# A two-layer graph network: the last h2 tile behind the next half-head's z, maxima and row spreading in mid half-head, second rows through TensorE, eight-chunk last counting step

## What was changed

- TensorE does the sixth h2 tile of a half-head behind the six z tiles of the next one, before the first h tile; the last one of each half of the nodes is done behind the loop. The first pair of half-heads of the second half of the nodes is written ahead of the loop too. Before the denominator TensorE waits until the last h tile has been read.
- VectorE takes the maxima of half-head `u + 2` in step 6, not in step 13; those of half-head 2 are taken in step 1 of half-head 1, those of half-head 3 in step 13 of it. The rows are spread in step 7 of half-head `u`, for half-head `u + 2`, not at the start of the half-head before their use.
- Half-head 1's rows are made by TensorE (`to_row` into bank 1, once before the last z products of half-head 0 and once between its first two z tiles) and copied by ScalarE; the turning of the second mask moves one z tile back. Half-head 0's first terms read the rows in PSUM; ScalarE's copies come behind them.
- In half-head 0 the third W1 tile is split in step 6, not in step 7, and the zeroing of the six h2 banks comes behind step 6's other work. In half-head 1 the weights are made in steps 4 to 11. The second W2 tile is split in step 7, not in step 1.
- In the count, TensorE waits for each chunk by itself, and the last step of the last group takes eight chunks for each bank instead of four. VectorE's semaphore increments come before the count, not behind it; ScalarE's early Exp no longer waits for the root.

```diff
@@ -292,15 +292,18 @@
             sp.dma_start(ab_rows[par][:], ab_dram[par].partition_broadcast(P)).then_inc(m_abr[par], 16)
 
         W1_AT = {0: 0, 1: 1, 7: 2, 8: 3, 9: 4, 10: 5}
-        W2_AT = {0: 0, 1: 1, 9: 2, 10: 3, 11: 4, 12: 5}
+        W2_AT = {0: 0, 7: 1, 9: 2, 10: 3, 11: 4, 12: 5}
         P_AT = {2: 0, 3: 1, 4: 2, 5: 3, 8: 4, 9: 5, 10: 6, 11: 7}
-        USUAL = (W1_AT, W2_AT, P_AT, 12, 13)
-
-        FIRST = ({7: 2, 8: 3, 9: 4, 10: 5}, {7: 0, 8: 1, 9: 2, 10: 3, 11: 4, 12: 5},
-                 {6: 0, 7: 1, 8: 2, 9: 3, 10: 4, 11: 5, 12: 6, 13: 7}, 14, 15)
+        USUAL = (W1_AT, W2_AT, P_AT, 12, 13, 6, 7)
+
+        FIRST = ({6: 2, 8: 3, 9: 4, 10: 5}, {7: 0, 8: 1, 9: 2, 10: 3, 11: 4, 12: 5},
+                 {6: 0, 7: 1, 8: 2, 9: 3, 10: 4, 11: 5, 12: 6, 13: 7}, 14, 15, None, None)
+        SECOND = (W1_AT, W2_AT, {4: 0, 5: 1, 6: 2, 7: 3, 8: 4, 9: 5, 10: 6, 11: 7}, 12, 13, 13, 13)
 
         def plan(u):
-            return FIRST if isinstance(u, int) and u == 0 else USUAL
+            if isinstance(u, int) and u < 2:
+                return (FIRST, SECOND)[u]
+            return USUAL
 
         def load_w1(sp, u, at, j, i):
 
@@ -321,7 +324,7 @@
             at = counter(sp, u0)
             for j in range(2):
                 u = reg(sp, u0 + j)
-                w1_at, w2_at, p_at, sum_at, last = plan(u)
+                w1_at, w2_at, p_at, sum_at, last, max_at, spread_at = plan(u)
                 if isinstance(u, int) and u == 0:
                     sp.wait_ge(m_top, DT + S)
                     sp.dma_start(as_row[:], logit_rows[1:2, :].to_broadcast([P, N])).then_inc(m_as, 16)
@@ -329,7 +332,8 @@
                         load_w1(sp, u, at, j, i)
                     sp.wait_ge(m_mkept, DT)
                     sp.dma_start(mask_dram[0], mask[:]).then_inc(s_mst, 16)
-                spread(sp, reg(sp, u + 1), (j + 1) % 2)
+                if isinstance(u, int) and u == 1:
+                    spread(sp, 2, 0)
                 if isinstance(u, int) and u == 0:
                     sp.wait_ge(s_mk2, DT)
                     sp.dma_start(mask_dram[1], mask1).then_inc(s_mst, 16)
@@ -340,6 +344,8 @@
                         load_w1(sp, u, at, j, w1_at[t])
                     if t in w2_at:
                         load_w2(sp, u, at, j, w2_at[t])
+                    if t == spread_at:
+                        spread(sp, reg(sp, u + 2), j)
 
         @block.sync
         def _(sp):
@@ -356,11 +362,12 @@
                     sp.dma_start(wv[:, k, :], W1n[:, k, h, :]).then_inc(s_w[k], 16)
             sp.dma_start(b1r, env["b1"].rearrange("(c p) -> c p", p=P)).then_inc(s_b1, 16)
 
-            for s in (m_abr[1], *m_w1, *m_w2, m_store, m_as):
+            for s in (*m_w1, *m_w2, m_store, m_as):
                 sp.sem_inc(s, S)
-            for s in (m_abs, m_abr[0]):
+            for s in m_abr:
                 sp.sem_inc(s, 16 + S)
-            sp.sem_inc(m_mask, 32 + S)
+            for s in (m_mask, m_abs):
+                sp.sem_inc(s, 32 + S)
             sp.wait_ge(s_v, 2 * KT * H)
             for i in range(2):
                 sp.dma_start(w2r[:, i, :], W2v[:, i, :]).then_inc(m_w2[i], 16)
@@ -585,21 +592,30 @@
         def exponent_terms(dve, at, j, s, par, hv, first=False):
 
 
-            if first and s == 0:
-                dve.wait_ge(m_fkept, 1)
+            rows = [ab_rows[par][:, a, :] for a in range(2)]
+            second = isinstance(hv, int) and hv == 1
+            if first:
+                if s == 0:
+                    rows = [bank[1], bank[0]]
+                    dve.wait_ge(m_first, 1)
+                else:
+                    dve.wait_ge(m_fkept, 2)
+            elif second:
+                if s == 0:
+                    dve.wait_ge(m_fkept, 4)
             elif s == 0:
                 dve.wait_ge(m_abr[par], at(j, 8, 8 if par else 16))
             ring = 3 if first else 2
             if s >= ring or not first:
                 dve.wait_ge(m_p, at(j, NT, s + 1 - ring))
-            dve.tensor_scalar(slot(ta, s, first), ab_rows[par][:, 0, :], lc[:, s, bass.ds(hv, 1)], 0.0, ALU.add, ALU.min)
+            dve.tensor_scalar(slot(ta, s, first), rows[0], lc[:, s, bass.ds(hv, 1)], 0.0, ALU.add, ALU.min)
             if s >= ring or not first:
                 dve.wait_ge(m_pl, at(j, NT, s + 1 - ring))
             if not first:
                 dve.wait_ge(m_sum, at(j, NT - 1, 0 if s < 2 else max(1, s - 2)))
-            if first and s == 0:
-                dve.wait_ge(m_fkept, 2)
-            dve.tensor_scalar(slot(tb, s, first), ab_rows[par][:, 1, :], lc02[:, s, bass.ds(hv, 1)], 0.0, ALU.add,
+            elif s == 0:
+                dve.wait_ge(m_first, 2)
+            dve.tensor_scalar(slot(tb, s, first), rows[1], lc02[:, s, bass.ds(hv, 1)], 0.0, ALU.add,
                               ALU.min).then_inc(m_terms, 1)
 
         def exponent(dve, at, j, s, first=False):
@@ -727,8 +743,6 @@
                             if n + 1 < KT:
                                 z_scaled(dve, at, j, n + 1, ps[:, n + 1, :])
                             z_low(dve, at, j, n)
-                        for n in range(KT):
-                            dve.memset(ps[:, n, :], 0.0).then_inc(m_zero, 1)
                     if t == 0:
                         dve.wait_ge(m_den, at(j, 1, 1))
 
@@ -772,18 +786,24 @@
                         w2_low(dve, at, j, w2_at[t])
                     if t == sum_at + 1:
                         sum_low(dve, at, j + 1, par)
-                    if t == last:
+                    if first and t == KT:
+                        for n in range(KT):
+                            dve.wait_ge(m_zt, n + 1 + S)
+                            dve.memset(ps[:, n, :], 0.0).then_inc(m_zero, 1)
+                    if isinstance(u, int) and u == 1 and t == 1:
+                        maxima(dve, 2, 0)
+                    if t == max_at:
                         maxima(dve, reg(dve, u0 + (j + 2)), j)
 
         @block.vector
         def _(dve):
-            count_edges(dve)
             for s in (m_top, m_small, m_ab, m_terms, m_expo, m_p, m_pl, m_deneps, m_rden, m_zt, m_zl, m_w1l,
                       m_w2l, m_neg, m_elu, m_hl, m_keep, m_zero, m_b1):
                 dve.sem_inc(s, S)
 
             dve.sem_inc(m_sum, NT - 1 + S)
             dve.sem_inc(m_sumlow, 1 + S)
+            count_edges(dve)
             first_weights(dve)
             for half in range(2):
                 if half == 0:
@@ -890,8 +910,7 @@
             act.activation(lc[:].rearrange("p t c -> p (t c)"), columns, ACT.Copy).then_inc(s_lc, 1)
             act.activation(lc02[:].rearrange("p t c -> p (t c)"), columns, ACT.Copy, scale=SLOPE).then_inc(s_lc, 1)
             act.activation(b1c[:], ps[:, 6, P:P + H * KT], ACT.Copy).then_inc(s_lc, 1)
-            act.wait_ge(s_root, 1)
-            act.activation(stat[:, 4, :], stat[:, 4, :], ACT.Exp)
+            act.activation(rden[:, HALF - 1:HALF], ident[:, 0:1], ACT.Exp)
 
         def exponential(act, at, j, s, first=False):
             act.wait_ge(m_expo, at(j, NT, s + 1))
@@ -952,8 +971,8 @@
             for t in range(DT):
                 act.wait_ge(m_top, t + 1 + S)
                 act.activation(mask[:, t, :], ps[:, t, :].bitcast(BF16), ACT.Copy).then_inc(m_mkept, 1)
+            act.wait_ge(m_terms, 1 + S)
             for a in range(2):
-                act.wait_ge(m_first, a + 1)
                 act.activation(ab_rows[0][:, a, :], bank[1 - a], ACT.Copy).then_inc(m_fkept, 1)
             for s in range(NT + 2):
                 if s < NT:
@@ -963,6 +982,10 @@
                 if s >= 2:
                     act.wait_ge(s_addhi, s - 1)
                     act.activation(near[:, s - 2, HALF:N], ct[:, s - 2, HALF:N], ACT.Sign).then_inc(s_near2, 1)
+            for a in range(2):
+                act.wait_ge(m_first, a + 3)
+                act.activation(ab_rows[1][:, a, :], bank[1], ACT.Copy).then_inc(m_fkept, 1)
+
             def keep_second_mask(t):
                 act.wait_ge(s_mp2, t + 1)
                 act.activation(mask1[:, t, :], bank[1].bitcast(BF16), ACT.Copy, scale=-FAR, bias=FAR)\
@@ -1051,9 +1074,9 @@
                         mm.then_inc(s_lrp, 1)
 
         def count_products(pe, g):
-            steps = [(0, 1), *((j,) for j in range(2, CG - 4)), tuple(range(CG - 4, CG))]
+            last = 4 if g < NG - 1 else RING
+            steps = [(0, 1), *((j,) for j in range(2, CG - last)), tuple(range(CG - last, CG))]
             for step in steps:
-                hots_ready(pe, g * CG + step[-1])
                 for b in range(NT):
                     if step[0] == 0 and g >= 1:
                         pe.wait_ge(s_low, NT * (g - 1) + b + 1)
@@ -1063,6 +1086,8 @@
                             pe.wait_ge(s_lr, b - 5)
                     for j in step:
                         c = g * CG + j
+                        if b == 0:
+                            hots_ready(pe, c)
```

(38 more changed lines are left out.)

## The program it belongs to

```python
def gat_layer(x, W, a_s, a_d, b, edge_index, concat):     # layer one: 8 heads of 768, layer two: 1 head
    h = (x @ W).reshape(n, H, C)
    alpha_s = jnp.einsum('nhc,hc->nh', h, a_s)
    alpha_d = jnp.einsum('nhc,hc->nh', h, a_d)
    e = jax.nn.leaky_relu(alpha_s[src] + alpha_d[dst], 0.2)
    m = jax.ops.segment_max(e, dst, num_segments=n)
    e = jnp.exp(e - m[dst])
    alpha = e / (jax.ops.segment_sum(e, dst, num_segments=n)[dst] + 1e-16)
    out = jax.ops.segment_sum(h[src] * alpha[:, :, None], dst, num_segments=n)
    out = out.reshape(n, H * C) if concat else out.mean(axis=1)
    return out + b

h = jnp.maximum(_layernorm(x), 0.0)                        # x is 1024 x 768, 16384 edges
h = jax.nn.elu(gat_layer(h, W1, a_src1, a_dst1, b1, edge_index, True))
x = x + gat_layer(h, W2, a_src2, a_dst2, b2, edge_index, True)
h = jnp.maximum(_layernorm(x), 0.0)
x = x + convolution(h, edge_index)                         # symmetric normalised graph convolution
```

## The kernel as it stood

| what | value |
| --- | --- |
| measured time, median (lowest to highest) | 1906.89 us (1905.44 to 1907.26) |
| profiled execution: its time, its span | 1904.31 us, 1902.5 us |
| mean granted TensorE clock, share of full speed | 0.972 |
| PE (TensorE matmuls) busy in the span | 1764.5 us, 93% |
| DVE (VectorE) busy in the span | 1470.5 us, 77% |
| ACT (ScalarE) busy in the span | 766.8 us, 40% |
| stretch 160 to 260 us (end of counting, first maxima): PE, DVE busy | 93.95, 67.78 us of 100 |
| stretch 260 to 360 us (half-head 0): PE, DVE busy; granted clock | 84.41, 84.11 us of 100; 0.90 |
| stretch 560 to 760 us (half-heads in the loop): PE, DVE busy; granted clock | 197.51, 159.36 us of 200; 1.00 |
| stretch 760 to 960 us (half-heads in the loop): PE, DVE busy; granted clock | 197.31, 157.09 us of 200; 1.00 |

### One profiled run, no edit

The page is one execution under the profiler, slowest core; times in us unless marked ns, Lnnn a source line. Parts: engine busy times, 40 slices in busy tenths (PEclk is TensorE's granted clock), DMA queues, the critical chain, the costliest instruction groups (busy, mean ns, idle before and its releaser), DMA issues. The chain is left out here.

```text
span 1902.5 us, 25245 instructions
## 1 busy us (share of the span) xinstructions
PE 1764.5 (93%) x8688; PEld 1184.2 (62%) x8688; DVE 1470.5 (77%) x2532; ACT 766.8 (40%) x1174; POOL 74.2 (4%) x59
## 2 busy tenths in 40 slices
PE   7999978999999999999989999999999999186889
PEld 3444434757767576675848567685766758186449
DVE  8988678877877787787778778777877877879841
ACT  4676044433535344353434434353443535125120
POOL 0000000000000000000000000000000000622300
PEclk9999989999999999999999999999999999688899
DMA  7452022222332323322232332222233222310001
GB/s 260 135 156 72 26 67 83 67 94 72 98 103 59 90 62 97 98 75 94 66 112 67 95 90 81 102 59 90 64 95 95 85 95 64 133 34 1 30 29 67
DMA packets 131351, 159.86 MB, mean 84 GB/s; under 512 B 23144, under 2 KB 98712, under 8 KB 128416
## 3 DMA queue, kind: packets, MB, share of 16 engines
q1 hardware_dynamic: 130192, 155.21, 26.4%
q10 hardware_dynamic: 1040, 3.15, 0.4%
HBM read 151.41 MB, written 6.92 MB: 83 GB/s over the span
## 5 line engine op out<-in xcount | busy, mean ns | idle before, releaser
L1156 PE MATMUL ps<-p_high,xh 128*128 128x512 f16 x720 | 273.1, 379 | 4.8 <-DVE work L650 3.5
L1156 PE MATMUL ps<-p_low,xh 128*128 128x512 f16 x720 | 272.9, 379 | 3.0 <-issue 3.0
L1156 PE MATMUL ps<-p_high,xl 128*128 128x512 f16 x720 | 272.9, 379 | 0.0
L1176 PE MATMUL ps<-z_high,w_high 128*128 128x512 f32 x576 | 231.0, 401 | 20.9 <-DVE z_low L654 14.0
L1066 PE MATMUL ps<-dst_hot,src_hot 128*128 128x512 f16 x1024 | 222.9, 381 | 12.3 <-DVE dst_hot L499 12.3
L1176 PE MATMUL ps<-z_low,w_high 128*128 128x512 f32 x576 | 225.7, 392 | 0.0
L1176 PE MATMUL ps<-z_high,w_low 128*128 128x512 f32 x576 | 225.6, 392 | 0.0
L1066 PEld LDWEIGHTS ps<-dst_hot,src_hot 128*128 128x128 f16 x1024 | 100.3, 98 | 134.4 <-issue 14.0
L918 ACT ACTIVATE z_high<-work 128x512 fp32r<-128x512 f32 x96 | 60.4, 630 | 234.1 <-DVE work L650 234.1
L1191 PE MATMUL ps<-w_high,h_high 128*128 128x512 f32 (+1 forms) x768 | 149.2, 336 | 0.3 <-DVE w_low L663 0.3
L1191 PE MATMUL ps<-w_low,h_high 128*128 128x512 f32 (+1 forms) x768 | 149.4, 337 | 0.0
(11 more groups left out here) (232 smaller groups left out, 2997.0 us busy)
## 6 DMA issues: line engine op xcount, KB each, us to landing
w_raw<-in_L_gnn_W_dram SPq DMA_DIRECT2D x196, 384.0 KB, 3.5
wv<-in_L_gnn_W_dram SPq DMA_DIRECT2D x48, 384.0 KB, 3.5
mask_half<-mask_dram SPq DMA_DIRECT2D x16, 1024.0 KB, 8.2
as_row<-logit_rows SPq DMA_DIRECT2D x18, 512.0 KB, 6.1
ab_rows<-ab_dram SPq DMA_DIRECT2D x17, 512.0 KB, 4.9
arow<-in_L_gnn_a_src_dram SPq DMA_DIRECT2D x8, 384.0 KB, 4.6
arow<-in_L_gnn_a_dst_dram SPq DMA_DIRECT2D x8, 384.0 KB, 5.6
xt<-in_x_dram ACTq DMA_DIRECT2D x1, 3072.0 KB, 21.6
```

Source lines behind the costliest of these rows:

```text
L1156: mm = pe.matmul(bank[(k + 1) % 2], a[:, s, kk], b[j][:, s, :], start=(s == 0 and n == 0), stop=(s == NT - 1 and n == 2))
L1176: mm = pe.matmul(bank[(i + 1) % 2], a[:, i % 2, k, :], b[:, k, :], start=(k == 0 and n == 0), stop=(k == KT - 1 and n == 2))
```

## Measured

The edit saved 1.1% of the run time.

| kernel | median | lowest to highest |
| --- | --- | --- |
| before, beside it | 1907.08 us | 1905.44 to 1907.32 |
| changed | 1885.28 us | 1884.84 to 1885.52 |

The ratio is 0.9887 (95% interval 0.9870 to 0.9904): faster by 21.8 us. The two profiled executions differ by less, 1902.5 and 1883.6 us of span, so 18.9 us of it can be looked up in the traces.

A forecast was written before the change was run, and what follows sets the result against it. TensorE was taken to set the pace in the half-heads (busy 197.4 of 200 us), so only its waits could be won: -13 - 3 - 3.5 + 2.5 - 3 + 5 = -15 us, giving 1892 us, within 1884 to 1901.

The forecast's parts named there:

- an h2 tile put between z and h is longer than the longest z_low wait, so 13 us go: Half-head boundaries: an h2 tile of about 4.7 us outlasts the longest z_low wait, 2.6 us; 13 of 14.0 us go.
- maxima and row loads away from the boundary save 3 us of waits for the scaled z: Late z stage: with maxima and row loads moved away, 3 of TensorE's 3.5 us of waits for scaled z go.
- 3.5 us at the end of the count: End of the count: eight chunks a bank (some 2 us) and moved increments freeing most issue save 3.5 us together.
- half-head 0 costs about 4.5 us: Half-head 0: row matmuls +2.5 us, earlier w_low -3 us, grown wait for p_sums_low +5 us.
- 16 more row matmuls: Half-head 0: TensorE's added row matmuls cost about 2.5 us; 16 took 3.78 us before.
- The 7.0 us for w_low: Half-head 0: the earlier w_low saves perhaps 3 of 7 us, as the h2 tile behind needs the same VectorE work.
- The wait for p_sums_low: Half-head 0: TensorE's wait of 1.1 us grows with the tile moved behind z, about 5 us lost.
- The way to slower that the prediction named: VectorE's maxima in steps 1 and 6 delay scaled z and h parts, 1.5 us in 15 half-heads; about 1914 us; slower 0.05.

## Review

### Why the prediction was right on the time, and where its reasoning failed

The time was forecast as 1892 us, within 1884 to 1901; it came to 1885.28 us, faster as forecast and near the lower end. That the sum came so near was in part luck: it added up as two separate gains what was won only by both moves together.

**The main cause.** TensorE no longer waits for VectorE at the boundaries of the half-heads: in the loops a half-head of 82.0 to 83.6 us became one of 81.1 to 81.9 us (half-heads 3 to 14 without the 8th), and TensorE's waits for z_low (the low part of the scaled z, which VectorE writes) fell from 14.0 to 1.5 us. This comes from two moves together and from neither alone. With the sixth h2 tile put back at the end of its half-head the kernel took 1905.95 us; with the maxima and row loads put back there 1945.26 us; with both put back 1915.41 us; with both moved 1885.28 us (the kernel before: 1907.08 us). Against the kernel before, some 13 to 14 us of the second and the third of these times come from late row loads at two places alone, the boundary of the node halves and layer one's end. Half-heads 9 to 14 of the profiled executions have neither of these places in them:

| kernel | half-heads 9 to 14, together, us |
| --- | --- |
| before | 497.03 |
| sixth h2 tile, maxima and row loads all put back | 494.82 |
| sixth h2 tile put back | 496.68 |
| maxima and row loads put back | 508.76 |
| row loads alone put back | 486.72 |
| sixth h2 tile put back, maxima a quarter as wide | 486.88 |
| both moved (the changed kernel) | 487.73 |

VectorE needs some 5.8 us in one piece for a half-head's maxima. That piece has to stand where TensorE has work that needs nothing of VectorE, and the h2 tile, 4.17 us long, is such work. With both moved, tile and maxima stand side by side between z and h. Two runs show that the maxima's time is the heart of it. With the tile at its old place and the maxima in the middle, but each of them 0.42 us long instead of 1.22 us (they read a quarter of the columns), the kernel took 1885.19 us instead of 1905.95; half-heads 9 to 14 won 9.8 us of this, half-heads 3 to 7 nothing; there TensorE stood 6.9 us in issue behind its loop's jumps back (5.0 us with whole maxima). And with only the row loads put back it took 1892.74 us, so of the 60 us lost when maxima and rows both went back, 52.5 us came with the maxima. They held up VectorE the more as it also stood some 3 us in issue behind them at each of the loops' five jumps back (14.6 us in the kernel before, 15.2 us with maxima and rows put back, none listed in the changed kernel).

**The step "an h2 tile put between z and h is longer than the longest z_low wait, so 13 us go".** The amount was about right (12.5 us of listed waits), but the tile alone does not win it. The tile was counted by its length alone, and that as 4.7 us, from busy times of matmuls that overlap; from start to start it is 4.17 us. With the tile moved and the maxima left at the end, the waits for z_low did stay at 1.5 us, but 24.3 us of waits for the scaled z and 19.6 us for the denominator came, and the kernel was slower than before. The step failed because it did not ask what the tile had covered at its old place: VectorE's maxima ahead of the denominator.

**The step "maxima and row loads away from the boundary save 3 us of waits for the scaled z".** These waits fell from 3.5 to 2.0 us, so half of the 3 us. Before, none of them stood at a usual boundary: 2.2 us lay in the first half-head of the second half of the nodes and 1.3 us in half-head 1. The step's real worth is the one told above, and 4.3 us in that first half-head of the second half, more than the sum had there: it went from 88.13 to 83.85 us of equal work, as waits for z_low (2.6 us), the scaled z (2.2 us) and the denominator (1.3 us) went or shrank. With the tile put back and the maxima still in the middle it took 83.74 us, so this part is not the tile's; with the row loads alone put back it took 88.26 us of equal work.

**The step "3.5 us at the end of the count".** Right in kind, 2.3 us by the trace: VectorE's first maximum starts at 255.16 instead of 257.47 us, and TensorE's first product at 269.26 instead of 271.52 us.

**The step "half-head 0 costs about 4.5 us".** By the trace 3.6 us at equal work. The 16 more row matmuls took 2.1 us (two groups of 1.05 us; 2.5 forecast). The 7.0 us for w_low went, but 3.6 us came for the h2 tile's own w_low, 3.4 us saved (3 forecast). The wait for p_sums_low grew from 1.1 to 6.0 us (5 us more forecast): VectorE's sum is ready when it is, and the tile no longer fills the time until then. Not in the sum: half-head 1 won 2.4 us and half-head 2 lost 2.5 us.

**The way to slower that the prediction named**, maxima in the middle that hold up the h tiles' parts, was a real one. With the tile put back it happened, as 14.5 us of waits for w_low in 16 places. In the changed kernel the tile covers it.

**What the sum missed.** Half-heads 9 to 14 won 9.3 us, 1.6 us each, against 1.1 us each in 3 to 7. Before, TensorE had 4.3 us of issue waits there, behind three jumps back of its loop. The change also writes TensorE's first pair of that half ahead of the loop, and in its trace these waits are gone, with 44 packets of instructions instead of 65. The Trainium skill, in "Runtime: NRT & Kernel Launch", section "Instruction fetch mechanics", says that a taken branch to a target outside the pages at hand makes an engine wait until they are fetched; the traces agree with that by those waits and packets. But this edit alone in the kernel before gave 1907.28 us against 1906.44 us: the waits and the packets went, and waits for z_low rose from 14.0 to 19.8 us. So it can have helped only together with VectorE's move. With both moves put back and this edit left in, half-heads 9 to 14 took 494.82 us for 497.03, so by itself it is worth some 2 us of the 9.3 at most; how much it adds beside the moves, no run separates. At layer one's end 2.1 us were won, where VectorE no longer takes maxima that nobody reads before it copies h2; this was only read from the trace. The traces account for 18.9 of the 21.8 us. The rest lies between the profiled execution of the kernel before (1904.31 us) and its median (1907.08 us), within the spread of its runs (1903.97 to 1911.23 us beside the experiments), and stays unexplained.

### What to carry to other kernels

When work that needs no other engine is moved, ask first what the other engines did under its cover: the tile that would hide one wait uncovered longer ones. Moves that share such a cover have to be judged together; here the maxima's move without the tile's left the time of before (1905.95 us), the tile's without the maxima's was 38 us worse than before (some 13 us of it from where that run put the row loads), and both gave 21.8 us. A wait is worth its length only if nothing else is late behind it: TensorE's issue waits went away by an edit of their own, other waits took their place, and the time stayed.

### What the runs showed of the hardware beyond that

- The instruction waits move with the code: with the tile put back, 5.0 us of them stood at two jumps back of the first loop (2.6 us the longest), where neither the kernel before nor the changed one has any. VectorE had waits of 2.9 us at its five jumps back in the kernel before; no wait of TensorE for the denominator is listed at them, as the sixth h2 tile stood there.
- A longer wait of TensorE went with a lower granted clock: in the kernel with maxima and rows back, the half-head with one wait of 3.2 us showed 0.98 and 82.96 us of PE busy time, the one ahead of it, with shorter waits, 1.00 and 81.65 us. Where that happens, a wait costs more than its own length.
